# Eps as a third group of the moments' aggregate, in place of an addition on GpSimd

**Trace summary.** How to read it: one execution, slowest core, us unless ns; L and a number is a source line. 1 busy time by engine, 2 the same in 40 slices (tenths; PEclk the granted TensorE clock), 3 DMA queues, 4 the chain that set the end, 5 groups by cost and what they waited for, 6 DMA issues and landing times.

```text
span 96.6 us, 2024 instructions
## 1 busy us (share of the span) xinstructions
PE 91.3 (94%) x568; PEld 76.6 (79%) x568; DVE 73.2 (76%) x291; ACT 70.9 (73%) x220; POOL 49.0 (51%) x77
## 2 busy tenths in 40 slices
PE   5999999899999999999999999999999999999950
PEld 1346667498999999999999999999998779695930
DVE  4433792999789999959999789969988195988550
ACT  2775519999799999978988894889695976635410
POOL 7004764958644557363953997547004806128700
PEclk9999999999999999999999999999999999999998
DMA  2990000000000000000000000000000003047364
GB/s 20 271 303 22 0 0 0 0 7 0 0 0 7 0 0 0 0 10 0 0 3 0 0 3 0 7 0 0 0 0 0 7 0 104 2 136 223 89 161 143
DMA packets 3845, 3.67 MB, mean 38 GB/s; under 512 B 425, under 2 KB 3834, under 8 KB 3834
## 3 DMA queue, kind: packets, MB, share of 16 engines
q1 hardware_dynamic: 3482, 3.23, 11.9%
q10 hardware_dynamic: 352, 0.30, 1.0%
HBM read 1.49 MB, written 2.05 MB: 37 GB/s over the span
## 4 chain that ended last, share of the span: by engine, by line
PE 90%; ACT 2%; POOL 2%; DVE 1%; issue 1%; DVEq 0%; POOLq 0%
PE bank_o L522 15%; PE bank_s L497 14%; PE bank_at L509 7%; PE bank_pv L482 7%; PE bank_pv L473 7%; PE bank_s L558 6%; PE bank_x L395 5%; PE bank_nt L548 4%; PE bank_nt L462 4%; PE bank_x L536 4%; PE bank_pv L548 3%; PE bank_pv L371 3%; PE bank_x L381 2%; PE bank_at L404 2%; ACT squared L727 1%; PE bank_x L445 1%
## 5 line engine op out<-in xcount | busy, mean ns | idle before, releaser
L522 PE MATMUL bank_o<-pv,at_sb 125*125 125x129 f32 x128 | 16.8, 273 | 0.0
L522 PEld LDWEIGHTS bank_o<-pv,at_sb 125*125 125x125 f32 x128 | 15.7, 187 | 0.6 <-issue 0.5
L497 PE MATMUL bank_s<-n1t,pv 128*125 128x250 f32 x64 | 16.1, 374 | 0.0
L815 ACT ACTIVATE a<-bank_s,neg_max 125x250 f32<-125x250 f32 x32 | 13.3, 477 | 2.3 <-DVE neg_max L1064 2.3
L823 ACT ACTIVATE at_sb<-bank_at 125x500 f32<-125x500 f32 x16 | 9.5, 595 | 3.3 <-PE bank_at L509 2.7
L497 PEld LDWEIGHTS bank_s<-n1t,pv 128*125 128x125 f32 x64 | 10.8, 187 | 0.8
L1064 DVE TENSOR_REDUCE neg_max<-bank_s 125x2 f32<-125x500 f32 x16 | 10.6, 665 | 0.2
L299 POOL TENSOR_TENSOR hb_all<-h_all,rows_sb 125x512 f32<-125x512 f32 (+1 forms) x9 | 10.4, 1168 | 0.8 <-DVE h_all L1075 0.8
L293 POOL TENSOR_TENSOR h_all<-h_all,rows_sb 125x512 f32<-125x512 f32 x6 | 7.6, 1272 | 6.1 <-DVE h_all L1038 6.1
L1075 DVE SCALAR_TENSOR_TENSOR h_all<-bank_o,rinv_keep,h_all 125x128 f32<-125x128 f32 x32 | 9.8, 347 | 0.6
L473 PE MATMUL bank_pv<-n1t,qk_w 128*128 128x250 f32 x32 | 9.5, 378 | 0.3 <-ACT n1t L800 0.3
(11 more groups left out here) (140 smaller groups left out, 200.5 us busy)
## 6 DMA issues: line engine op xcount, KB each, us to landing
out_dram<-hb_all SPq DMA_DIRECT2D x7, 224.0 KB
x_all<-x_dram SPq DMA_DIRECT2D x8, 125.0 KB, 3.2
w_sb<-weights_dram SPq DMA_DIRECT2D x1, 192.0 KB, 3.9
out_dram<-hb_all SPq DMA_DIRECT2D x6, 26.0 KB
tok_w<-tok_dram ACTq DMA_DIRECT2D x1, 130.0 KB, 3.0
w_sb<-weights_dram SPq DMA_DIRECT2D x1, 128.5 KB, 3.4
out_dram<-hb_all ACTq DMA_DIRECT2D x1, 112.0 KB
out_dram<-hb_all SPq DMA_DIRECT2D x1, 112.0 KB
```

The lines of the kernel that those rows point to most:

```text
L497: last = nc.tensor.matmul(s_ps[b % 2][:, a, :], p_sb(b)[:, a * H:(a + 1) * H], n1t[b % 2][:, :], start=True, stop=True)
L522: last = nc.tensor.matmul(o_ps[:, a, 0:DV], at_sb[:, c, a * H:(a + 1) * H], v_sb(b, c), start=(c == 0), stop=(c == 1))
L815: last = nc.scalar.activation(a_sb[b % 2][:, a, :], s_ps[b % 2][:, a, :], ACT.Exp, bias=neg_max[b % 2][:, a:a + 1])
```

**Timings so far.**

| what | value |
|---|---|
| median time of 3 runs | 99.12 us (98.9 to 99.12) |
| span of the profiled execution | 96.6 us |
| PE (TensorE matmul) busy | 91.3 us, 94% of the span |
| DVE (VectorE) busy | 73.2 us, 76% |
| ACT (ScalarE) busy | 70.9 us, 73% |
| POOL (GpSimd) busy | 49.0 us, 51% |
| chain that ended last | PE 90%, ACT 2%, POOL 2%, DVE 1%, issue 1% |
| granted TensorE clock, mean | 0.996 |

**Reference program.**

```python
def _layernorm(x, axis=-1, eps=1e-05):
    m = jnp.mean(x, axis=axis, keepdims=True)
    v = jnp.var(x, axis=axis, keepdims=True)
    return (x - m) / jnp.sqrt(v + eps)

h = tok(x)      # conv of 3 taps, linear map, x_n = (x - mu) * rsqrt(var + 1e-05), then * ln_g + ln_b
h = h + attn(_layernorm(h, axis=-1), kernel)    # scores, softmax, one row masked, values
h = h + ffn(_layernorm(h, axis=-1), W1, b1, W2, b2)   # tril(W1), gelu, tril(W2)
```

**Patch.** The stores for the moments get nine numbers for a tile instead of six. GpSimd fills the last three once at the start, with a count of 0, a mean of 0 and a sum of squares of 128 eps. bn_stats writes the first six, and bn_aggr reads all nine, so that the variance it writes already has eps in it. GpSimd's power then reads that variance directly, and its additions go. The variances of x keep their additions; in `shared_root` this is now an addition in place to four columns, ahead of the wait for the moments.

```diff
-        bn1 = sb("bn1", [H, NB, 2, 6])
-        bn2 = sb("bn2", [H, NB, 2, 6])
+        bn1 = sb("bn1", [H, NB, 2, 9])
+        bn2 = sb("bn2", [H, NB, 2, 9])
...
             def head_root_1(b):
                 cols = slice(12 + 2 * b, 14 + 2 * b)
                 pool.wait_ge(stats1, b + 1)
-                pool.tensor_tensor(ve_head[:, cols], mv_head[:, cols, 1], eps[:, 0:2], ALU.add).then_inc(ve_1_ready, 1)
-                pool.wait_ge(ve_1_ready, b + 1)
-                pool.tensor_tensor(root_head[:, cols], ve_head[:, cols], neg_half[:, 0:2], ALU.pow)\
+                pool.tensor_tensor(root_head[:, cols], mv_head[:, cols, 1], neg_half[:, 0:2], ALU.pow)\
                     .then_inc(root_1_ready, 1)
...
                 if i + 3 < NP:
                     pool.wait_ge(xvar_ready, 2 * i + 8)
+                    pool.tensor_tensor(mv_all[:, i, 0:4, 1], mv_all[:, i, 0:4, 1], eps[:, 0:4], ALU.add).then_inc(ve_ready, 1)
+                    pool.wait_ge(ve_ready, i + 1)
                     lo = 0
                 pool.wait_ge(stats1, 2 * i + 6)
-                pool.tensor_tensor(ve_all[:, i, lo:8], mv_all[:, i, lo:8, 1], eps[:, lo:8], ALU.add)\
-                    .then_inc(ve_ready, 1)
-                pool.wait_ge(ve_ready, i + 1)
-                pool.tensor_tensor(root_all[:, i, lo:8], ve_all[:, i, lo:8], neg_half[:, lo:8], ALU.pow)\
+                pool.tensor_tensor(root_all[:, i, lo:8], mv_all[:, i, lo:8, 1], neg_half[:, lo:8], ALU.pow)\
                     .then_inc(root_ready, 1)

-            def second_root(n, first, count):
+            def second_root(first, count):
                 cols = slice(first, first + count)
                 pool.wait_ge(stats2, (first + count) // 2)
-                pool.tensor_tensor(ve_2[:, cols], mv_2[:, cols, 1], eps[:, 0:count], ALU.add).then_inc(ve2_ready, 1)
-                pool.wait_ge(ve2_ready, n)
-                pool.tensor_tensor(root_2[:, cols], ve_2[:, cols], neg_half[:, 0:count], ALU.pow)\
+                pool.tensor_tensor(root_2[:, cols], mv_2[:, cols, 1], neg_half[:, 0:count], ALU.pow)\
                     .then_inc(root2_ready, 1)
...
+            pool.memset(bn1[:, :, :, 6:8], 0.0).then_inc(bn_zeroed, 1)
+            pool.memset(bn1[:, :, :, 8:9], D * EPS).then_inc(bn_eps, 1)
+            pool.memset(bn2[:, :, :, 6:8], 0.0).then_inc(bn_zeroed, 1)
+            pool.memset(bn2[:, :, :, 8:9], D * EPS).then_inc(bn_eps, 1)
             head_root_x(0, 0, 2)
...
-                    last = nc.vector.bn_stats(bn1[:, b, a, :], h_all[:, b, a, :])
+                    last = nc.vector.bn_stats(bn1[:, b, a, 0:6], h_all[:, b, a, :])
...
             def gather_1(b):
                 dve.wait_ge(bn1_ready, b + 1)
+                if b == 0:
+                    dve.wait_ge(bn_zeroed, 2)
+                    dve.wait_ge(bn_eps, 2)
                 for a in range(2):
                     last = nc.vector.bn_aggr(mv_1(b, a), bn1[:, b, a, :])
...
-                    last = nc.vector.bn_stats(bn2[:, b, a, :], h_all[:, b, a, :])
+                    last = nc.vector.bn_stats(bn2[:, b, a, 0:6], h_all[:, b, a, :])
```

More of the change, by code:

```diff
@@ L123, in audio_tower @@
         mv_all = sb("mv_all", [H, NP - 2, 8, 2])
-        ve_all = sb("ve_all", [H, NP - 2, 8])
         root_all = sb("root_all", [H, NP - 2, 8])
         mv_2 = sb("mv_2", [H, 4 * NP, 2])
-        ve_2 = sb("ve_2", [H, 4 * NP])
         root_2 = sb("root_2", [H, 4 * NP])
-        bn1 = sb("bn1", [H, NB, 2, 6])
-        bn2 = sb("bn2", [H, NB, 2, 6])
+        bn1 = sb("bn1", [H, NB, 2, 9])
+        bn2 = sb("bn2", [H, NB, 2, 9])
         n1 = [sb(f"n1_{p}", [H, 2, D]) for p in range(2)]
@@ L176, in audio_tower @@
             sem(n) for n in ("landed_tok", "landed_w", "landed_f", "landed_rows", "out_done"))
-        pads_zeroed, v0_ones, roots_consts, ident_zeroed, ident_ready, cen_filled, cen_ready, blk_zeroed, neg_ones_ready, token_ready = (
-            sem(n) for n in ("pads_zeroed", "v0_ones", "roots_consts", "ident_zeroed", "ident_ready", "cen_filled", "cen_ready",
+        pads_zeroed, v0_ones, roots_consts, bn_zeroed, bn_eps, ident_zeroed, ident_ready, cen_filled, cen_ready, blk_zeroed, neg_ones_ready, token_ready = (
+            sem(n) for n in ("pads_zeroed", "v0_ones", "roots_consts", "bn_zeroed", "bn_eps", "ident_zeroed", "ident_ready", "cen_filled", "cen_ready",
                              "blk_zeroed", "neg_ones_ready", "token_ready"))
@@ L186, in audio_tower @@
                              "wv_mm", "wv_ready", "w1_mm", "w1_ready"))
-        tap0_ready, own_tap_ready, tap1_ready, conv_ready, x_mm, xvar_ready, ve_x_ready, root_x_ready, ve_1_ready, root_1_ready, ve_ready, root_ready, ve2_ready, root2_ready = (
+        tap0_ready, own_tap_ready, tap1_ready, conv_ready, x_mm, xvar_ready, ve_x_ready, root_x_ready, root_1_ready, ve_ready, root_ready, root2_ready = (
             sem(n) for n in ("tap0_ready", "own_tap_ready", "tap1_ready", "conv_ready", "x_mm", "xvar_ready",
-                             "ve_x_ready", "root_x_ready", "ve_1_ready", "root_1_ready", "ve_ready", "root_ready", "ve2_ready", "root2_ready"))
+                             "ve_x_ready", "root_x_ready", "root_1_ready", "ve_ready", "root_ready", "root2_ready"))
         x_scaled, h_head, h_ready, bn1_ready, stats1, bn2_ready, stats2, hb_ready = (
@@ L350, in _ @@
             shared_root(4)
-            second_root(1, 0, 8)
+            second_root(0, 8)
             add_beta(7)
@@ L356, in _ @@
             add_b2(4)
-            second_root(2, 8, 8)
-            second_root(3, 16, 8)
+            second_root(8, 8)
+            second_root(16, 8)
             add_b2(5)
-            second_root(4, 24, 4)
-            second_root(5, 28, 2)
-            second_root(6, 30, 2)
+            second_root(24, 4)
+            second_root(28, 2)
+            second_root(30, 2)
             add_b2(6)
```

**After the run.** Change in run time: -3.9%.

The changed kernel took 96.94 us (median of 4 executions, 94.87 to 99.03), the kernel before 99.01 us (98.58 to 99.12, 4 executions). The ratio is 0.9612 (95% interval 0.953 to 0.9693): faster by 3.9%, where 98.9 us had been forecast. The times of the changed kernel are two pairs, 94.87 and 94.91 us, and 98.96 and 99.03 us, and the ratio compares only the first pair with the four of before.

A forecast was written before the change was run, and what follows sets the result against it. The prediction took TensorE's matmuls to bound the kernel, in one unbroken run from about 18.8 to 91.9 us. It summed 99.12 - 0.19 - 0.03 = 98.9 us, range 98.6 to 99.25 us.

The forecast's parts named there:

- small differences: Whole kernel: 0.19 us from the head and a further 0.03 us, taken off 99.12 us.
- The addition that leaves the chain of waits: Head, second batch: without GpSimd's eps addition the root ends about 0.27 us sooner, ScalarE's scaling starts about 0.19 us sooner.
- The gain that was to reach the end: TensorE's unbroken run behind the head: shifts by the head's whole gain, about 0.19 us, to the end.
- The price on VectorE: VectorE's 64 aggregates of about 156 ns: a few ns more each, 0.5 us in all, off the path.
- The rival in which they would have grown by half: VectorE's aggregates grow by half: 0.31 us cost against 0.28 saved, VectorE carries 5 us more, 99.5 us; slower had chance 0.11.
- The four fills: GpSimd at the start: the four new fills fall into its empty time before 8.5 us.

**Why the prediction was wrong.**

**The main cause.** The forecast was 98.9 us, 0.2 us below the kernel before. The changed kernel's median was 96.94 us, and the two low ones of its four times, which the ratio counts, lie 3.9% below the kernel before. This gain is not the change's. It is TensorE's clock in the first 16 us: in some executions of this program it rises from 1.2 to 2.4 GHz right behind the six filler matmuls that run ahead of the work, near 4.4 us, and in the others only at 14 to 16 us. Then the matmuls of the head take up to twice as long, and the first scores start 4.0 us later (19.52 against 15.53 us). In the comparison two of four executions of the changed kernel had the low times of the early rise and none of four of the kernel before. In 35 executions of the unchanged kernel before 8 took 94.44 to 94.99 us and 27 took 97.93 to 99.23 us; of 16 of the changed kernel 6 took 94.57 to 94.91 us and 10 took 98.02 to 99.32 us. The medians of the groups are 94.76 and 94.77 us, and 98.92 and 98.98 us. Run on one chip, the low groups have a ratio of 1.0009 (0.9983 to 1.0034). With only one filler matmul the changed kernel took 98.49 to 99.45 us four times out of four; with ten the kernel without the change took 95.32 us in one, and its trace has the early rise. That the comparison met two low times on one side and none on the other is, as far as these runs can tell, luck.

**The step that failed.** The prediction took 99.12 us for the kernel's one time and summed small differences from it. Its sum had no term for the clock, although the profile of before showed that there was one to be had: a pair of f32 matmuls of 256 columns took 1.06 us at 12.74 us and 0.59 us at 18.10 us of the same trace. A head at half rate for 10 us is up to 5 us that can come or go with no instruction changed (an estimate from these two rows; 4.0 us were measured). That belonged into the range at its lower end, and it was not there. The forecast of 98.9 us lies close to the changed kernel's late group (median 98.98 us), but so does the kernel without the change (98.92 us): this bears out none of the gain that was forecast.

**The addition that leaves the chain of waits.** The prediction let GpSimd's root for the second batch end sooner without its addition, and ScalarE's scaling, the transpose and all behind them start 0.19 us sooner. It read this from one trace, with the rise near 14 us, and whether the gain is there depends on when the clock rises. With the rise near 16 us it is 0: ScalarE's scaling begins 0.09 us behind its own squares with the addition (18.71 us, in the kernel before with two waits more on VectorE) and without it (18.68 us, in the changed kernel with one filler). A trace of the unchanged kernel with the rise at 15.58 us has no piece of GpSimd in its chain of waits at all. With the early rise, between the two kernels with ten fillers, the gain is 0.26 us, and it is another addition's: the first batch's, not the second's. At the rise near 14 us the changed kernel has no trace, so the 0.19 us there remain untested.

**The gain that was to reach the end.** The prediction shifted the unbroken run of matmuls behind the head by the whole gain, to the end. That holds up to VectorE's last addition: between the kernels with ten fillers 0.24 of the 0.26 us were left there. The prediction missed what follows. The change puts two waits into VectorE's stream, and in each of the four traces of kernels with the change the last addition but one starts only after 0.40 us in which it waits for nothing that the profile shows; the three traces of the kernel before do not have this. Those four end 3.03 to 3.46 us after VectorE's last addition, the three of before 2.90 to 2.96 us. Two satisfied waits put alone into the kernel before did the same (0.40 us, and 3.15 us to the end). In the trace with 3.46 us the late store of that addition held up the last store on ScalarE by 0.4 us; in the others the last store was issued within 0.04 us of the last addition, and what makes them end later is not shown. So the gain of the head is mostly or wholly given back: with ten fillers 0.24 us became 0.04 us at the end of the span.

**The price on VectorE.** The prediction let each aggregate grow by a few ns, 0.5 us in all and off the path. That was nearly right: 156 became 163 ns, some 0.45 us over 64 of them. One pair of them lies on the chain of waits in the traces with the early rise, 0.26 to 0.27 us long against 0.25 us, so the price was not wholly off the path. The rival in which they would have grown by half did not happen. The four fills ended at 2.77 us, in GpSimd's empty time, as forecast.

**What stays open.** Why one execution rises early and the next does not, no trace here shows; in the trace of before TensorE was busy for all of the 9 us from 4 to 13 us, and the clock stayed low. The Trainium skill, page "TensorE: Matmul & The Clock Gate", section "What's actually happening", says that the same kernel meets different numbers of slow matmuls from run to run, depending on the clock gate's phase at the kernel's start; the two groups of one unchanged program agree with that. The same section of the Trainium skill puts the penalty of the slow start at under 1% of a typical kernel's span; here the late rise costs 4.2% (98.92 against 94.76 us), and the measurement decides. Whether the change alters how often the early rise comes can't be told from 8 of 35 and 6 of 16. Why two waits cost 0.40 us so far behind them stays open too.

**What to carry to other kernels.**

Before forecasting tenths of a microsecond, look whether equal matmuls take equal times from the start of the trace to its end; a column that reads 1.00 for the clock does not settle it. If they don't, the kernel can have two times, and a few executions of each version compare the luck of the start. Compare within a group, or lay two traces with the same rise side by side. A removed instruction is worth the gap to the next constraint at that place (here ScalarE's squares or TensorE's own work: 0 to 0.26 us), and instructions added anywhere to an engine's stream are worth a look at the end of that stream.

**What the runs showed of the hardware.**

- The column of the granted clock read 1.00 from 4 to 13 us in a trace whose matmuls ran there at half rate, and in one whose matmuls ran at full rate. The first clock records of the two begin at 13.88 and 4.45 us, and ahead of them the column counts the clock as full.
- Ten fillers ahead of the work did not make the early rise the rule: 5 of 8 executions had its low times, with 6 fillers 14 of 51 (the kernels before and after), with 1 none of 4. These counts are too small to say how much the fillers decide.
- Two satisfied waits put into VectorE's stream near 11 us brought 0.40 us of idle time ahead of an addition 80 us later. One trace shows it with the waits alone, four with the whole change, and none of three without them.
